# A hybrid block (scan layer, FFN, recurrent attention, FFN) on one core: scan products on GpSimd in pairs of tiles, and half of the products with C

**Profile.** How to read it: one execution, slowest core, us unless ns; L and a number is a source line. 1 busy time by engine, 2 the same in 40 slices (tenths; PEclk the granted TensorE clock), 3 DMA queues, 4 the chain that set the end, 5 groups by cost and what they waited for, 6 DMA issues and landing times.

```text
span 1723.9 us, 18980 instructions
## 1 busy us (share of the span) xinstructions
PE 1461.0 (85%) x4800; PEld 713.7 (41%) x4800; DVE 1521.4 (88%) x2045; ACT 1211.0 (70%) x1993; POOL 1265.8 (73%) x970
## 2 busy tenths in 40 slices
PE   5245589779999998899799998899989988999987
PEld 2011234234534552354434453354534553546464
DVE  3399989889999999999999999999999999976561
ACT  3647688856698778968598767889688677664621
POOL 0788987987598877988688867998588978742340
PEclk9567689879999999999899999999999998999999
DMA  8535344324345324453345414553435433321211
GB/s 245 200 110 172 134 141 164 127 92 163 97 145 190 115 100 161 157 175 101 104 139 189 138 56 153 197 193 105 134 121 164 132 119 113 102 63 52 83 49 31
DMA packets 163518, 225.20 MB, mean 131 GB/s; under 512 B 13457, under 2 KB 104082, under 8 KB 163410
## 3 DMA queue, kind: packets, MB, share of 16 engines
q1 hardware_dynamic: 163410, 223.99, 40.0%
HBM read 179.90 MB, written 39.85 MB: 127 GB/s over the span
## 4 chain that ended last, share of the span: by engine, by line
PE 39%; DVE 9%; ACT 6%; issue 5%; POOL 5%; DMA 2%; SPq 1%; DVEq 0%; POOLq 0%; ACTq 0%
PE ps_r L1347 24%; PE ps_r L1356 11%; POOL bu L905 3%; PE ps_y L1398 3%; DVE ps_d L1220 2%; ACT ps_d L1064 1%; DVE bu L1227 1%; ACT L947 1%; DVE sums L1314 1%; PE ps_r L1354 1%; DMA win<-w_in_dram 1%; DVE sums L1308 1%; POOL bu L910 1%; DVE bu L1220 1%; DVE ps_r L1299 1%
## 5 line engine op out<-in xcount | busy, mean ns | idle before, releaser
L905 POOL TENSOR_TENSOR bu<-rep,bc 128x512 f32<-128x512 f32 x512 | 651.2, 1297 | 133.0 <-PE ps_y L1398 114.5
L1064 ACT ACTIVATE ps_d<-rep,scale_a 128x512 f32<-128x512 f32 x512 | 338.1, 684 | 178.5 <-DVE bu L1227 163.4
L1220 DVE TENSOR_TENSOR_SCAN ps_d<-ps_d,bu 128x512 f32<-128x512 f32 x384 | 457.8, 1215 | 6.1 <-ACT ps_d L1064 4.5
L1347 PE MATMUL ps_r<-xT,wgu 128*128 128x512 f32 x768 | 353.5, 606 | 19.4 <-ACT hf L1086 4.5
L1347 PE MATMUL ps_r<-mix,wkv 128*128 128x512 f32 x512 | 250.7, 625 | 32.4 <-DVE yr L1329 8.0
L1227 DVE TENSOR_TENSOR bu<-ps_d,bc 128x512 f32<-128x512 f32 x384 | 251.1, 677 | 0.5
L947 ACT ACT_TABLE_LOAD x191 | 245.1, 1283 | 3.4
L1347 PEld LDWEIGHTS ps_r<-xT,wgu 128*128 128x128 f32 x768 | 142.4, 192 | 225.2 <-issue 215.3
L1398 PE MATMUL ps_y<-bu,sel 128*32 128x512 f32 x1024 | 151.5, 666 | 96.2 <-POOL bu L910 52.9
L922 POOL TENSOR_TENSOR kv<-sums,kv 128x1024 f32<-128x1024 f32 x64 | 150.7, 2355 | 83.7 <-DVE sums L1314 83.3
L910 POOL TENSOR_TENSOR bu<-bu,bc 128x512 f32<-128x512 f32 x128 | 162.7, 1273 | 31.5 <-DVE bu L1220 30.8
(11 more groups left out here) (100 smaller groups left out, 2047.7 us busy)
## 6 DMA issues: line engine op xcount, KB each, us to landing
rep<-dd_scratch SPq DMA_DIRECT2D x128, 512.0 KB, 4.9
wgu<-gu_scratch SPq DMA_DIRECT2D x96, 256.0 KB, 3.3
bc<-bc_scratch SPq DMA_DIRECT2D x64, 256.0 KB, 3.9
dd_scratch<-dd SPq DMA_DIRECT2D x32, 512.0 KB, 3.7
win<-w_in_dram SPq DMA_DIRECT2D x64, 128.0 KB, 2.4
wkv<-w_k_dram SPq DMA_DIRECT2D x64, 128.0 KB, 2.8
wkv<-w_v_dram SPq DMA_DIRECT2D x64, 128.0 KB, 3.2
wr<-w_r_dram SPq DMA_DIRECT2D x64, 128.0 KB, 3.2
```

The lines of the kernel that those rows point to most:

```text
L905: pool.tensor_tensor(bu[:, i % BU, :], rep[:, g % REP, 1, :], bc[:, 0, q, :], ALU.mult)\
L1064: act.activation(ps_d[D_BANK[i]][:, :], rep[:, g % REP, 0, :], ACT.Exp, scale=scale_a[:, a, NQ * j + q:NQ * j + q + 1]).then_inc(decay_rea ...
L1220: dve.tensor_tensor_scan(states, d[:, :], bu[:, i % BU, :], 0.0, ALU.mult, ALU.add)\
L1347: last = pe.matmul(dst, lhs, rhs, start=n == 0, stop=n == len(pairs) - 1)
```

**Old kernel.**

| what | value |
|---|---|
| time, median of 3 runs | 1724.32 us (1724.05 to 1731.85) |
| the profiled execution's own time | 1725.72 us |
| its span | 1723.9 us |
| busy: PE | 1461.0 us (85%) |
| busy: DVE | 1521.4 us (88%) |
| busy: ACT | 1211.0 us (70%) |
| busy: POOL | 1265.8 us (73%) |
| mean granted TensorE clock | 0.933 of full speed |

**Reference program.**

```python
x = x + attn_a(layernorm(x))     # 512 inner channels, 16 states
x = x + ffn(layernorm(x))        # hidden 768, integer weights / 127
x = x + attn_b(layernorm(x))     # 1024 channels
x = x + ffn(layernorm(x))

# attn_a, the scan
A_bar = exp(dt[..., None] * A)                       # (T, 512, 16)
Bu = dt[..., None] * Bm[:, None, :] * xc[..., None]
h[t] = A_bar[t] * h[t - 1] + Bu[t]
y = einsum('bldn,bln->bld', h, Cm) + D * xc
y = (y * silu(z)) @ W_out.T

# attn_b
mix(e) = e * x[t - 1] + (1 - e) * x[t + 1]           # for R, K, V, each its own e
out = (sigmoid(R) * A / B) @ Wo.T + bo               # A, B: running sums of e*V and e
```

**Modification.**

- A unit of GpSimd's product with B (`g_bu`) covers two neighbouring tiles in one instruction of 128x1024, with B broadcast over the two; it waits for both tiles' `rep`.
- GpSimd's product with C (`g_hc`) covers a pair as well, the first two tiles of each group of four. VectorE does the other two (it did three).
- The step of the mixes (`v_step`) is taken per half of the channels and written into the PSUM bank that held the turned activations; its last column is an instruction of its own. The three mixes become six, each reading the step from PSUM, and the bank is released after the last of them.
- The bias of the output projection is a product over all 128 rows (zeros but for one) in place of one over a single row; constants are set up for it.
- The units of all engines stand in a new order, with a new assignment of PSUM banks. Neither kernel has matmuls that only fill time.

```diff
-POOL_A = 1
+PAIRS = STEPS // 2
+POOL_PAIRS = (0, 2, 4, 6)
...
 def by_pool(i):
 
-    return i % NA == POOL_A
+    return i // 2 % 8 in POOL_PAIRS
...
-        wdt_bo = sb("wdt_bo", [RANK + 1, DIN])
+        wdt_bo = sb("wdt_bo", [P, DIN])
...
-        ones = sb("ones", [P, P])
+        one = sb("one", [P, 1])
+        bo_rows = sb("bo_rows", [P, P])
...
-        step = mix[:, 0, :, :]
...
-                "p_post": (post_read, i + 1), "fp_turn": (n_turned["f"], i + 1), "rp_turn": (n_turned["r"], i + 1),
+                "p_post": (post_read, i + 1), "rp_turn": (n_turned["r"], i + 1),
+                "fp_turn": (n_turned["f"], i + 1) if i < KC else (mix_ready, 2 * KC + i - KC + 1),
...
                         if q == 0:
                             wait_rep(pool, s, g)
+                            wait_rep(pool, s, g + 1)
...
-                        pool.tensor_tensor(bu[:, i % BU, :], rep[:, g % REP, 1, :], bc[:, 0, q, :], ALU.mult)\
+                        pool.tensor_tensor(bu[:, i % BU:i % BU + 2, :], rep[:, g % REP:g % REP + 2, 1, :],
+                                           bc[:, 0, q, :].unsqueeze(1).to_broadcast([P, 2, T]), ALU.mult)\
                             .then_inc(bu_ready.sem, 1)
                     elif unit == "g_hc":
                         j, q, a = tile_of(i)
-                        pool.wait_ge(scanned.sem, at(scanned, s, i + 1))
-                        pool.tensor_tensor(bu[:, i % BU, :], bu[:, i % BU, :], bc[:, 1, q, :], ALU.mult)\
+                        pool.wait_ge(scanned.sem, at(scanned, s, i + 2))
+                        pool.tensor_tensor(bu[:, i % BU:i % BU + 2, :], bu[:, i % BU:i % BU + 2, :],
+                                           bc[:, 1, q, :].unsqueeze(1).to_broadcast([P, 2, T]), ALU.mult)\
                             .then_inc(hc_pool.sem, 1)
...
-                        dve.wait_ge(bu_ready.sem, at(bu_ready, s, i + 1))
+                        dve.wait_ge(bu_ready.sem, at(bu_ready, s, i // 2 + 1))
...
                     elif unit == "v_step":
-                        prev = before(f)
-                        dve.wait_ge(n_turned["f"].sem, at(n_turned["f"], f, 2 * KC))
-                        dve.tensor_tensor(step, xT[:, :, 0:T], xT[:, :, 2:T + 2], ALU.subtract).then_inc(stepped.sem, 1)
+                        step = ps_r[BANK[f, "fp_turn", KC + i]]
+                        dve.wait_ge(n_turned["f"].sem, at(n_turned["f"], f, KC + i + 1))
+                        dve.tensor_tensor(step[:, 0:T - 1], xT[:, i, 0:T - 1], step[:, 1:T], ALU.subtract).then_inc(stepped.sem, 1)
+                        dve.wait_ge(stepped.sem, at(stepped, f, 2 * i + 1))
+                        dve.tensor_scalar(step[:, T - 1:T], xT[:, i, T - 1:T], 1.0, None, ALU.mult).then_inc(stepped.sem, 1)
                     elif unit == "v_mix":
...
-                        dve.scalar_tensor_tensor(mix[:, i, :, :], step, MIX[i], xT[:, :, 2:T + 2], ALU.mult, ALU.add)\
+                        dve.scalar_tensor_tensor(mix[:, i, k, :], step[:, :], MIX[i], xT[:, k, 2:T + 2], ALU.mult, ALU.add)\
                             .then_inc(mix_ready.sem, 1)
...
                 if bias:
-                    pe.matmul(d, ones[RANK:RANK + 1, 0:P], bo, start=True, stop=False)
+                    pe.matmul(d, bo_rows[:, :], wdt_bo[:, 0:C], start=True, stop=False)
```

The start of VectorE's list shows the kind of change in the orders:

```diff
-        "hv_stats hv_aggr hv_stats hv_aggr v_scale v_tap*12 hv_stats v_scan v_hc hv_stats hv_aggr*2 v_scan*3 "
-        "v_hc*2 v_scan v_hc v_scan*4 v_hc*3 v_scan v_tap v_scan*2 v_tap v_scan v_hc*3 v_scan*3 v_hc v_scan v_hc*2 "
...
+        "hv_stats hv_aggr hv_stats hv_aggr v_scale v_tap*12 v_scan*3 hv_stats*2 hv_aggr v_scan hv_aggr v_hc*2 "
+        "v_scan*5 v_hc*2 v_scan*3 v_hc*2 v_tap*2 v_scan*4 v_hc*2 v_scan*2 v_tap*2 v_scan v_skip v_scan v_gate "
```

More of the change, by code:

```diff
@@ L44, in by_pool @@
 def by_pool(i):
-    return i % NA == POOL_A
+    return i // 2 % 8 in POOL_PAIRS
 def hc_count(i):
-    n = sum(by_pool(k) for k in range(i + 1))
-    return i + 1 - n, n
+    pairs = sum(by_pool(2 * k) for k in range(i // 2 + 1))
+    return i + 1 - sum(by_pool(k) for k in range(i + 1)), pairs
 def last_use(g):
@@ L79 @@
 }
-NUMBERS = {"v_mix": (1, 2, 0), "a_in": tuple(range(JD, 2 * JD)), "v_tap": TAP_ORDER, "v_hc": tuple(i for i in range(STEPS) if not by_pool(i)),
-           "g_hc": tuple(i for i in range(STEPS) if by_pool(i))}
+NUMBERS = {"v_mix": tuple(KC * i + k for i in (1, 2, 0) for k in range(KC)), "a_in": tuple(range(JD, 2 * JD)), "v_tap": TAP_ORDER, "v_hc": tuple(i for i in range(STEPS) if not by_pool(i)),
+           "g_hc": tuple(i for i in range(0, STEPS, 2) if by_pool(i)),
+           "g_bu": tuple(range(0, STEPS, 2))}
 STAGE = {"hp_turn": "H", "p_in": "H", "p_xproj": "H", "p_dt": "H", "p_post": "F", "fp_turn": "F", "fp_gate": "F",
@@ new lines @@
+        "hp_turn*2 p_in*6 p_xproj p_in p_dt p_in p_dt*3 hp_turn*2 p_y p_in*4 p_y*5 p_in*2 p_y*2 p_in*2 p_y "
+        "p_xproj p_y p_dt p_y*2 p_dt p_y*3 p_dt p_y p_dt p_post*2 p_y*2 fp_turn fp_turn2 fp_turn fp_turn2 p_y*2 "
+        "fp_gate*3 fp_up*3 fp_gate fp_up hp_turn*2 p_y*2 fp_gate fp_up fp_gate fp_up p_y fp_down fp_down2 fp_down "
+        "p_y fp_down2 p_in*3 p_y p_in fp_turn fp_turn2 p_in p_y fp_turn fp_turn2 p_in*2 p_xproj p_in p_y p_dt p_k "
+        "p_v p_recept*3 p_y p_recept*3 p_k p_v p_recept p_dt p_y p_k p_v p_dt p_k p_y p_recept p_k p_v p_y p_k "
@@ new lines @@
+        "p_dt p_v*2 p_y p_k p_post p_wo p_wo2 p_y p_post p_y p_wo p_wo2 fp_turn fp_turn2 p_v fp_turn fp_turn2 p_k "
+        "fp_gate fp_up fp_gate fp_up p_y fp_gate fp_up p_y fp_gate fp_up fp_gate fp_up fp_gate p_v fp_up "
+        "hp_turn*2 p_y fp_down fp_down2 p_in fp_down p_y fp_down2 p_in p_y p_wo p_wo2 p_in fp_turn fp_turn2 p_in "
+        "fp_turn fp_turn2 p_in p_y p_wo p_in p_wo2 p_in*2 p_xproj p_k p_y p_dt rp_turn p_v rp_turn2 rp_turn "
+        "rp_turn2 p_y p_dt p_recept rp_gate*2 rp_up*2 rp_gate rp_up rp_gate rp_up p_y rp_gate*2 p_y rp_up*2 p_k "
@@ new lines @@
+        "rp_down rp_down2 p_v p_y rp_down rp_down2 p_y p_recept*2 p_k p_v p_k p_v p_y p_recept*3 p_k p_v p_dt "
+        "p_recept*2 p_y p_k p_v p_k p_post*2 p_v p_y p_wo p_wo2 p_wo fp_turn fp_turn2 fp_turn fp_turn2 p_wo2 "
+        "fp_gate fp_up p_y fp_gate fp_up fp_gate*2 fp_up p_y fp_up fp_gate fp_up p_dt p_k p_y p_v fp_gate fp_up "
+        "hp_turn*2 fp_down p_y fp_down2 fp_down fp_down2 p_wo p_wo2 fp_turn fp_turn2 p_wo fp_turn fp_turn2 p_wo2 "
+        "p_y p_in*2 p_y p_k p_in*2 rp_turn rp_turn2 rp_turn rp_turn2 p_in*2 p_v p_y p_in*2 p_k p_xproj p_y p_dt "
@@ new lines @@
+        "p_recept p_v p_recept*2 p_k p_dt p_y*2 p_v p_recept rp_gate rp_up rp_gate rp_up p_k p_v p_y p_recept "
+        "rp_gate rp_up p_recept rp_gate rp_up rp_gate rp_up rp_gate p_y rp_up p_recept p_k rp_down p_v p_y "
+        "rp_down2 rp_down rp_down2 p_y p_recept p_k p_y p_v p_wo p_wo2 p_post*2 p_y p_k p_v p_dt p_wo p_wo2 "
+        "fp_turn fp_turn2 fp_turn fp_turn2 p_k fp_gate*2 p_y fp_up*2 p_y fp_gate fp_up fp_gate fp_up p_y p_dt "
+        "fp_gate fp_up fp_gate fp_up p_y p_v fp_down hp_turn fp_down2 fp_down fp_down2 hp_turn p_y p_in*2 p_y "
@@ new lines @@
+        "p_wo p_wo2 p_wo p_wo2 fp_turn fp_turn2 fp_turn fp_turn2 p_in*2 p_y rp_turn rp_turn2 rp_turn rp_turn2 "
+        "p_in*2 p_y p_in p_k p_v p_xproj p_y p_dt p_in p_k p_y p_recept*2 p_v rp_gate p_recept p_k rp_gate p_y "
+        "rp_up*2 p_recept p_v rp_gate rp_up p_k p_y p_recept rp_gate p_v p_y p_dt rp_up rp_gate*2 rp_up*2 "
+        "p_recept*2 p_y rp_down rp_down2 p_y rp_down p_k rp_down2 p_y p_post*2 p_k p_recept p_y p_v p_wo p_wo2 "
+        "p_y fp_turn fp_turn2 fp_turn fp_turn2 p_v fp_gate fp_up fp_gate p_k fp_up p_y p_v fp_gate fp_up fp_gate "
@@ new lines @@
+        "p_wo fp_gate p_wo2 p_y fp_up*2 fp_gate fp_up p_k p_v p_y fp_down fp_down2 p_dt*2 fp_down fp_down2 p_wo "
+        "p_wo2 p_wo p_y*2 p_wo2 fp_turn fp_turn2 fp_turn fp_turn2 hp_turn*2 p_in p_k p_in rp_turn rp_turn2 "
+        "rp_turn rp_turn2 p_v p_in*2 p_recept p_in*2 p_xproj p_y*2 p_dt*2 p_in*2 p_recept p_y p_k p_v p_dt "
+        "p_recept p_y rp_gate rp_up p_k rp_gate rp_up p_v p_recept rp_gate rp_up p_k p_v p_y p_recept rp_gate "
+        "rp_up p_y rp_gate*2 rp_up*2 p_recept*2 p_y rp_down rp_down2 p_y p_k p_dt rp_down rp_down2 p_recept p_v "
@@ new lines @@
+        "p_y p_post*2 p_k*2 p_y p_v p_wo p_wo2 fp_turn fp_turn2 fp_turn fp_turn2 p_v fp_gate fp_up fp_gate*2 "
+        "fp_up p_y fp_up fp_gate fp_up fp_gate fp_up p_y fp_gate p_k fp_up p_y p_v p_wo p_wo2 fp_down fp_down2 "
+        "fp_down hp_turn p_y fp_down2 hp_turn p_in*2 p_wo p_wo2 p_y p_in*2 fp_turn fp_turn2 fp_turn fp_turn2 p_y "
+        "p_in*2 p_wo p_wo2 p_in p_k p_xproj rp_turn p_v rp_turn2 p_dt p_y p_dt p_in rp_turn rp_turn2 p_y p_k p_v "
+        "p_recept*3 rp_gate rp_up p_y rp_gate p_k rp_up p_v p_recept rp_gate p_k rp_up p_y p_v p_recept rp_gate "
@@ new lines @@
+        "rp_up rp_gate rp_up p_recept rp_gate rp_up p_recept p_y rp_down rp_down2 rp_down rp_down2 p_y p_k*2 p_dt "
```

(133 more changed lines are left out.)

406 lines of the change are left out of this document (132 added, 274 removed), and 118 rows, old and new, of tables (BANKS, ORDER).

**Estimate beforehand.** VectorE was taken to bound the 1434 us scan stretch: 87 us of products leave, idle grows from 59 to about 95 us, so the stretch takes about 1384, 50 less. Predicted 1674 us, range 1636 to 1714.

**Effect.** New time over old: 0.9763, so faster.

| | before | after |
|---|---|---|
| time, median | 1727.13 us (1724.05 to 1731.85, 4 runs) | 1686.34 us (1683.92 to 1689.76, 4 runs) |
| ratio to before | | 0.9763, 95% interval 0.9729 to 0.9796 |
| span of the profiled execution | 1723.9 us | 1683.0 us |
| mean granted TensorE clock | 0.933 | 0.936 |

The change makes the kernel faster by 2.4%, some 41 us. The first view is the busy time by stretch of the changed kernel: from the first scan to just behind the last one, and the rest.

A forecast was written before the change was run, and what follows sets the result against it.

The forecast's parts named there:

- VectorE sets the pace, and the end without scans keeps its length: Scan stretch: VectorE busy 1375 of 1434 us; the last 224 us, without scans, belong to TensorE and move little.
- 128 products at 677 ns leave VectorE, 87 us: VectorE's scan stretch: 128 of 384 products with C leave, 87 us, so about 1289 us of work remain.
- The mixes and the step count for nothing: VectorE's mixes and step, cut in two with PSUM reads, stay near their old cost; nothing counted.
- GpSimd gets 91 us more, to 1272 us in the stretch: GpSimd's scan stretch: B*u falls 651 to 603 us, C products rise 163 to 301; a pair saves about 0.24 us.
- VectorE then idles about 95 us: Scan stretch: VectorE's idle, 59 us before, becomes about 95 with GpSimd and TensorE close and pairs delaying the state sum.
- The sum, 50 us less: Scan stretch takes about 1384 us in place of 1434, 50 less.
- The strongest rival: Scan stretch: GpSimd becomes pacer, keeps 253 us idle, 1525 us there, about 1815 in all; chance of any slower end 0.08.

**Why the prediction was right, and where its steps missed.**

The main cause: in the scan stretch VectorE, busy for 96% of it, set the pace. Moving 128 of its products with C to GpSimd took 76 us of work from it, and 42 us of that reached the time. With GpSimd's products single again and three of four products with C on VectorE again, all else as changed, the kernel took 1741.7 us in place of 1686.3, and VectorE had 83 us more work in the stretch. In the lists that were tried the move pays only together with the rest of the change: the pair products and the move put into the old lists, with the old mixes, made the kernel slower, 1809.3 us (ratio 1.0483), with 199 us of VectorE idle in place of 59. The new lists without the move and the pairs gave 0.9% more time than before. Neither half showed a gain of its own. Lists made for either half alone, or the move without the pairs and with products elsewhere in the lists, were not tried.

- **VectorE sets the pace, and the end without scans keeps its length.** Right: that end took 224 us before and 226 after by windows set at whole microseconds, and the whole difference lies in the scan stretch.
- **128 products at 677 ns leave VectorE, 87 us.** The mechanism was right, the size was off: VectorE's work in the stretch fell by 76 us. The mean of one instruction counts its own start to end, and back to back the next one starts before that end. The timeline of the changed kernel (start us, us, engine, line) shows it (all of this kernel's products with C on VectorE: 240 of 256 overlap the next instruction and start 594 ns ahead of it on average):

```profile
163.95 2.32 DVE L1219 TENSOR_TENSOR_SCAN ps_d<-ps_d,bu 128x512 f32<-128x512 f32 x2
...
166.18 1.27 DVE L1226 TENSOR_TENSOR bu<-ps_d,bc 128x512 f32<-128x512 f32 x2
...
167.37 0.68 DVE L1235 TENSOR_TENSOR xg<-ps_y,szg 128x512 f32<-128x512 f32 x1
```

  Two products take 1.19 us from their start to the next instruction's, so 0.595 us each; 128 of these are 76 us. That this meets the fall of 76 us exactly is luck, as the fall also holds the mixes (5 us less) and shifts in other overlaps; put back right behind their scans, the 128 products brought 83 us. In the Trainium skill, the page "VectorE: DVE Perf Modes", section "The DRAIN you can't avoid", says that the next operation does not start until the pipe is empty, and that one that is not held starts earlier. Here the next one starts about 80 ns before the one ahead of it ends (0.68 less 0.595 us), so this trace shows the second case, and the stream's price is the start-to-start time.
- **The mixes and the step count for nothing.** Nearly: 37.7 + 11.2 us of work became 30.0 + 10.9 + 2.6, 5 us less.
- **GpSimd gets 91 us more, to 1272 us in the stretch.** Near: 82 us more, 1263. A pair took 2360 ns where 2355 was read off the addition. Cut in two, each half took 1277 ns, so a pair saves 2 x 1277 - 2360 = 194 ns and not 0.24 us: the 1297 ns of the single product was a mean that held 13 products of some 2.2 us, which began beside a mix; the other 499 took 1273 ns. By busy time the cut cost 55 us for 384 pairs, 0.14 us each, as GpSimd's instructions overlap the next one too. The Trainium skill, "GPSIMD Engine Reference", section "3.1 Elementwise — side-by-side cycle accounting", puts part of GpSimd's lag to two software hops of dispatch for each instruction; the saving agrees with a fixed price for each. With all pair instructions cut in two the kernel took 1706.8 us, 20 more.
- **VectorE then idles about 95 us, as GpSimd and TensorE are close and a pair product holds the sum over states back.** It idles 93. That GpSimd is close came true: the new idle time is mostly VectorE's own wait for B*u (29 us in place of 6.5). The other reason is not where the time went. TensorE's sum does wait for GpSimd's C products, before and after:

```profile
PE ps_y L1398 <- POOL bu L910: 52.9, 11, 24.9
```

```profile
PE ps_y L1400 <- POOL bu L908: 51.9, 17, 9.1
```

  Less one wait of 24.9 us at 75 us, these were 28 us before and are 52 after, so the sum does wait longer now that GpSimd has half of these products; with the pairs cut in two it waited 79 us, so it is not the pairing that makes it wait. And none of it shows as VectorE's idle time: VectorE's waits for TensorE in the stretch fell from 34.6 to 30.8 us, and GpSimd's for a free `bu` tile from 114.5 to 54.1. The 95 us had no sum behind them either; that they came so close is in part luck.
- **The sum, 50 us less.** The scan stretch shrank by 42: the 87 that should have been 76 is 11 us too much, and the idle time rose by 34 us where 36 were put down, which leaves 9.
- **The strongest rival, GpSimd keeps its 253 us of idle and the time ends near 1815.** It did not happen with the new lists, where GpSimd's idle time halved to 129 us. With the pairs and the move in the old lists it came out so: 240 us of idle and 1809 us. The risk was real and hung on the lists and mixes that came with the move, which the prediction did not name as the condition.

After the change neither VectorE nor GpSimd paces alone: 62 us of work taken from VectorE (half of each of its products with C left out) gave 12 us, 136 us taken from GpSimd in the same way gave 10, and both together 28. What the mixes and the bias product are worth by themselves was not tried; their rows move by 5 us of VectorE's time, and the output projection's products of TensorE by some 12 (129.5 + 22.8 to 121.0 + 19.6 us).

**What to carry to other kernels.**

Where one engine is full and another has a few hundred microseconds of idle time, moved work can pay, but here not at its full price: count what leaves at its start-to-start time, and let the gain end where the next engines come near. Where each engine works through a fixed list, the move and a new order belong together; tried in the old order, a good move can look bad (here 4.8% slower, where the whole change is 2.4% faster). Make the receiver's instructions longer when it pays a fixed price for each.

**What the runs showed of the hardware.**

- GpSimd's product of two float32 operands: 1277 ns for 128x512 and 2360 ns for 128x1024, so 2.1 ns a column and 0.19 us that do not grow with the columns, if the two sizes lie on one line. B broadcast over the two tiles costs nothing that shows (the addition of the same size, without a broadcast, took 2354).
- VectorE's mixes with both operands in SBUF and GpSimd's instructions took turns. In the trace of the kernel before, the 11 mixes that met no GpSimd instruction took 1186 to 1225 ns; the other 13 began while one ran, and each ended 1.08 us after it had ended. GpSimd's 13 products with B that began beside a mix or its step took 1.96 to 2.25 us in place of 1.27. One such place (start us, us):

```profile
1432.76 1.26 POOL L910 TENSOR_TENSOR bu<-bu,bc 128x512 f32<-128x512 f32 x1
1432.79 2.31 DVE L1280 SCALAR_TENSOR_TENSOR mix<-mix,xT 128x1024 f32<-128x1024 f32 x1
1433.98 2.25 POOL L905 TENSOR_TENSOR bu<-rep,bc 128x512 f32<-128x512 f32 x1
```

  The mixes before (both operands in SBUF, 1024 columns) and after (one in PSUM, 512 columns), as min/median/max in ns:

```profile
L1280 DVE SCALAR_TENSOR_TENSOR mix<-mix,xT x24: 1186/1314/2312, 287.2 to 1582.3; 128x1024 f32<-128x1024 f32 x24
```

```profile
L1282 DVE SCALAR_TENSOR_TENSOR mix<-ps_r,xT x48: 657/682/693, 291.2 to 1541.2; 128x512 f32<-128x512 f32 x48
```

  With one operand in PSUM none waits, though 20 of these 48 began while a GpSimd instruction ran. Beside the longer pair products, in the kernel with the pairs in the old lists, a mix with both operands in SBUF took up to 3360 ns, so the mixes in PSUM should be worth more with the pairs than without (an inference from these times, not run).
- The bias product of TensorE with a single row of weights (256 columns) took 436 ns on average in the kernel before, the one over all 128 rows 388 ns in the changed one.
